# Float32r weighing in the second attention, bf16 gate spreading, a fourth key buffer and an earlier image rounding in a four-layer gated block

## What was changed

The row weights of the second attention are multiplied in three float32r products instead of one float32 product. ScalarE takes the exponential twice, once into a float32r tile (`PH`) and once into a float32 tile (`P`); VectorE writes their difference (`PL`); the context rows come once by a converting DMA (`CNH`) and once raw, and GpSimd subtracts (`CNL`). Raw keys and raw rows share one buffer, for which the two batches of a pair take turns, and the folded matrix `M` is kept in DRAM between the two halves. In a step the score comes before the weighing. In the gated experts the expert weights are split into three bf16 parts and spread by one bf16 product with 51 or 27 rows, and the weights are loaded during the layer norm before. The fourth attention has four key buffers and eight query buffers instead of three and six, its value tiles are 18 columns wide instead of 32, and its loop is unrolled by eight instead of six. In the first attention the image is rounded at steps 0, 6 and 8 instead of 4, 6 and 8, and ahead of the reading of the image before it. The unused `attention` and `attend_half` are removed.

The diff, by function, cut to its core (left out are renamings from 3 to 4, 6 to 8 and `Batch` to `Eight`, which has a loop of 8, and the counts of semaphores):

```diff
@@ layer_norm
-def layer_norm(core, src, dst, tag, finish=None):
+def layer_norm(core, src, dst, tag, finish=None, loads=None):
...
         with nc.Block() as block:
+            if loads:
+                @block.sync
+                def _(sp):
+                    loads(sp)
+
             @block.tensor
@@ make_queries
-def make_queries(core, qp, M, cq, src, scale, half):
+def make_queries(core, qp, M, cq, src, scale, half, kept):
+
     nc, ps = core.nc, core.ps
-    qmm, qa, qd_ = core.queries_made, core.queries_act, core.queries_dve
+    qmm, qa, qd_, moved = core.queries_made, core.queries_act, core.queries_dve, core.folded_moved
     nch = NCH // 2
+    flat = M[:, :, :].rearrange("p h n -> p (h n)")
     with nc.Block() as block:
+        @block.sync
+        def _(sp):
+            if half == 0:
+                sp.dma_start(kept, flat).then_inc(moved.sem, 16)
+                sp.wait_ge(moved.sem, 16)
+            else:
+                sp.dma_start(flat, kept).then_inc(moved.sem, 16)
+
         @block.tensor
         def _(pe):
+            if half:
+                pe.wait_ge(moved.sem, 32)
             with pe.Fori(0, nch) as c:
@@ attention_normed (body of VectorE)
                             copy_values(b + 1, VALUE_STEPS.index(k))
+                        if k in (0, 6, 8) and (b + 2).there():
+                            round_image(b + 2, (0, 6, 8).index(k))
                         if k - 1 in IMAGE_STEPS and (b + 2).there():
                             see_image(b + 2, IMAGE_STEPS.index(k - 1))
-                        if k in (4, 6, 8) and (b + 2).there():
-                            round_image(b + 2, (k - 4) // 2)
                         if k == PAIR_STEP and b.r % 2 == 1 and (b - 3).there():
@@ attention_wide
     N = core.sb(f"{L}_N", [KA, H, D], F32, outer)
-    M = core.sb(f"{L}_M", [D, H, KA], F32, outer)
     cq = core.sb(f"{L}_cq", [KA, H], F32, outer)
+    kept = core.nc.dram_tensor(f"{L}_folded", (D, H * KA), F32).ap()
     S = {n: core.sig(f"{L}_{n}") for n in [*WIDE, "ones_set"]}
     with outer:
-        fold_weights(core, L, M, N, cq, scale, True, 64, None)
         for half in range(2):
...
                 qp = core.sb(f"{L}_qp{half}", [DC + 8, HB, HQ], F32, ctx)
-                make_queries(core, qp, M, cq, src, scale, half)
+                with ExitStack() as c1:
+                    M = core.sb(f"{L}_M{half}", [D, H, KA], F32, c1)
+                    if half == 0:
+                        fold_weights(core, L, M, N, cq, scale, True, 64, None)
+                    make_queries(core, qp, M, cq, src, scale, half, kept)
                 attend_wide(core, f"{L}{half}", S, qp, N, bo, half, ctx)
@@ attend_wide
     CL = [sb(f"cl{s}", [DC, NK], F32R) for s in range(2)]
-    CN = [sb(f"cn{s}", [KP, KT, KA]) for s in range(2)]
+    CNH = [sb(f"cnh{s}", [KP, KT, KA], F32R) for s in range(2)]
+    CNL = [sb(f"cnl{s}", [KP, KT, KA], F32R) for s in range(2)]
     P = sb("p", [KP, 2, HQ])
-    RAW = [sb(f"raw{s}", [DC, NK]) for s in range(2)]
+    PH = sb("ph", [KP, 2, HQ], F32R)
+    PL = sb("pl", [KP, 2, HQ], F32R)
+    RAW = sb("raw", [KP, NK])
+    raw_rows = RAW[:, 0:KT * KA]
     UE = sb("ue", [KA, HQ])
...
             def raw_keys(i, s):
-                sp.dma_start(RAW[s][:, :], batch(d["ctxT"][:, 0:DC, :], i, s)
+                sp.dma_start(RAW[0:DC, :], batch(d["ctxT"][:, 0:DC, :], i, s)
                              ).then_inc(S[f"raw_in{s}"].sem, 16)
...
             def rows(i, s):
-                sp.dma_start(flat(CN[s][:, :, :]), batch(d["ctxN"], i, s)
+                sp.dma_start(raw_rows, batch(d["ctxN"], i, s)
                              ).then_inc(S[f"rows_in{s}"].sem, 16)
...
                     if nxt:
-                        sp.wait_ge(*at(f"keys_split{s}", 3 * i + 3))
+                        sp.wait_ge(*at(f"rows_split{1 - s}", i + 1 + s))
                         raw_keys(i + 1, s)
-                        sp.wait_ge(*at("weighed", 24 * i + 12 * s + 14))
+                        sp.wait_ge(*at(f"keys_split{s}", 3 * i + 5))
                         rows(i + 1, s)
...
-            for s in range(2):
-                raw_keys(0, s)
-                rows(0, s)
+            raw_keys(0, 0)
+            sp.wait_ge(*at("keys_split0", 2))
+            rows(0, 0)
+            sp.wait_ge(*at("rows_split0", 1))
+            raw_keys(0, 1)
+            sp.wait_ge(*at("keys_split1", 2))
+            rows(0, 1)
             pairs(sp, body)
...
                 pool.wait_ge(*at(f"hi_in{s}", 16 * i + 16))
-                nc.gpsimd.tensor_tensor(CL[s][:, :], RAW[s][:, :], CH[s][0:DC, :].bitcast(F32),
+                nc.gpsimd.tensor_tensor(CL[s][:, :], RAW[0:DC, :], CH[s][0:DC, :].bitcast(F32),
                                         ALU.subtract).then_inc(S[f"keys_split{s}"].sem, 1)
...
                                         ALU.subtract).then_inc(S[f"keys_split{s}"].sem, 1)
+
+            def first_rows(i, s):
+                pool.dma_start(flat(CNH[s][:, :, :]), batch(d["ctxN"], i, s)).then_inc(S[f"rows_hi_in{s}"].sem, 16)
+
+            def rest_of_rows(i, s):
+                pool.wait_ge(*at(f"rows_in{s}", 16 * i + 16))
+                pool.wait_ge(*at(f"rows_hi_in{s}", 16 * i + 16))
+                nc.gpsimd.tensor_tensor(flat(CNL[s][:, :, :]), raw_rows, flat(CNH[s][:, :, :]).bitcast(F32),
+                                        ALU.subtract).then_inc(S[f"rows_split{s}"].sem, 1)
...
             for s in range(2):
+                first_rows(0, s)
                 split_keys(0, s)
+                rest_of_rows(0, s)
             for s in range(2):
...
                 max_row(i, 1)
+                if prev:
+                    pool.wait_ge(*at("weighed", 24 * i + 2))
+                    first_rows(i, 1)
                 for s in range(2):
...
                         norm(i - 1, 1)
+                        rest_of_rows(i, 1)
                     if s == 1:
...
                     if nxt and s == 0:
+                        pool.wait_ge(*at("weighed", 24 * i + 14))
+                        first_rows(i + 1, 0)
                         max_row(i + 1, 0)
+                        rest_of_rows(i + 1, 0)
...
                 if j == 0:
-                    pe.wait_ge(*at(f"rows_in{s}", 16 * i + 16))
+                    pe.wait_ge(*at(f"rows_split{s}", i + 1))
                     pe.wait_ge(*at("u_copied", 2 * i + s + 1))
-                pe.wait_ge(*at("exped", 24 * i + n + 3))
+                pe.wait_ge(*at("p_split", 24 * i + n + 1))
                 for a in range(2):
-                    mm = nc.tensor.matmul(U[:, a, :], CN[s][:, j, :], P[:, n % 2, a * HALF:(a + 1) * HALF],
-                                          start=(j == 0), stop=(j == KT - 1))
+                    q = slice(a * HALF, (a + 1) * HALF)
+                    nc.tensor.matmul(U[:, a, :], CNH[s][:, j, :], PH[:, n % 2, q], start=(j == 0), stop=False)
+                    nc.tensor.matmul(U[:, a, :], CNH[s][:, j, :], PL[:, n % 2, q], start=False, stop=False)
+                    mm = nc.tensor.matmul(U[:, a, :], CNL[s][:, j, :], PH[:, n % 2, q], start=False,
+                                          stop=(j == KT - 1))
                 mm.then_inc(S["weighed"].sem, 1)
...
                         chunks(i + 1, k // 12, k % 12)
-                    if k % KT:
-                        weigh(i, k)
-                        aside(i, k, prev, nxt)
                     if k + 2 < 24:
...
                         score(i + 1, k - 22)
-                    if k % KT == 0:
-                        aside(i, k, prev, nxt)
-                        weigh(i, k)
+                    weigh(i, k)
+                    aside(i, k, prev, nxt)
...
                     act.wait_ge(*at("weighed", 24 * i + n + 1))
+                    nc.scalar.activation(two(PH[:, n % 2, :]), SB[n % 2], ACT.Exp)
                     nc.scalar.activation(two(P[:, n % 2, :]), SB[n % 2], ACT.Exp
...
+            def split(i, n):
+
+                dve.wait_ge(*at("exped", 24 * i + n + 3))
+                nc.vector.tensor_tensor(PL[:, n % 2, :], P[:, n % 2, :], PH[:, n % 2, :].bitcast(F32),
+                                        ALU.subtract).then_inc(S["p_split"].sem, 1)
+
             def body(i, prev, nxt, after):
...
                         chunk_max(i + 1, k // 12, k % 12)
+                    if k + 1 < 24:
+                        split(i, k + 1)
+                    elif nxt:
+                        split(i + 1, 0)
                     if k == 3 and prev:
...
                 chunk_max(0, k // 12, k % 12, True)
+            split(0, 0)
             pairs(dve, body)
@@ clipped_pass
         return core.sb(f"{L}_{n}", shape, dt, c)
-    KS = [sb(f"ks{s}", [128, PAIRS * NK + 4], BF16) for s in range(3)]
-    QS = [sb(f"qs{s}", [128, HQ + 16], BF16) for s in range(6)]
+    KS = [sb(f"ks{s}", [128, PAIRS * NK + 4], BF16) for s in range(4)]
+    QS = [sb(f"qs{s}", [128, HQ + 16], BF16) for s in range(8)]
```

(137 more changed lines are left out.)

542 lines of the change are left out of this document (21 added, 521 removed).

## The computation

```python
#: layer 1 (the second attention; the kernel folds Wq Wk^T into the queries and Wv Wo into the output)
q = (x @ Wq).reshape(B, Nq, 16, 64); k = (context @ Wk).reshape(B, Nk, 16, 64); v = (context @ Wv).reshape(B, Nk, 16, 64)
attn = softmax(einsum('bqhd,bkhd->bhqk', q, k) / sqrt(64), axis=-1)
out = einsum('bhqk,bkhd->bqhd', attn, v).reshape(B, Nq, 1024) @ Wo + bo
#: layers 1 and 2, feed-forward: top 2 of 16 (8) experts, weights in comb, with shared experts beside them
h = silu(einsum('td,edm->tem', flat, wg)) * einsum('td,edm->tem', flat, wu) * comb[:, :, None]
out = shared + einsum('tem,emd->td', h, wd)
#: layer 3 (the fourth attention), heads of 8
attn = clip(einsum('bhqd,bkhd->bhqk', q, k) * 8 ** -0.5, -10000.0, 10000.0); attn = softmax(attn, axis=-1)
#: layer 2's attention reads integer images of the context, the first of which is made during layer 0's attention
qx = clip(round(x / i_scale), -128, 127); out = einsum('...i,oi->...o', qx, qW) * (w_scale * i_scale) + b
```

## The kernel as it stood

| | |
|---|---|
| time, median of 3 | 4983.73 us (4971.25 to 4986.12) |
| profiled execution | 4962.91 us, its span 4961.3 us |
| busy over the span | TensorE 79%, weight loads 51%, VectorE 56%, ScalarE 41%, GpSimd 29% |
| first attention, 250 to 1000 us | TensorE busy 649 of 750 us, granted clock 0.92 to 0.96 |
| second attention, 1500 to 2000 us | TensorE busy 500 of 500 us, granted clock 1.00; VectorE 210, ScalarE 151, GpSimd 142 us |
| fourth attention, 4000 to 4750 us | TensorE busy 629, VectorE 660 of 750 us, granted clock 0.91 to 0.94 |
| VectorE maximum in the second attention (L1919) | 384 times, 1199 ns each |
| ScalarE exponential there (L1904) | 384 times, 917 ns each |

### Profiler output for the unedited kernel

The page is one execution under the profiler, slowest core; times in us unless marked ns, Lnnn a source line. Parts: engine busy times, 40 slices in busy tenths (PEclk is TensorE's granted clock), DMA queues, the critical chain, the costliest instruction groups (busy, mean ns, idle before and its releaser), DMA issues. The chain is left out here.

```text
span 4961.3 us, 85276 instructions
## 1 busy us (share of the span) xinstructions
PE 3898.6 (79%) x32918; PEld 2525.8 (51%) x32918; DVE 2756.8 (56%) x3246; ACT 2048.5 (41%) x2705; POOL 1450.1 (29%) x1907
## 2 busy tenths in 40 slices
PE   7388888844369999979999964299586788888885
PEld 7166556622236666636666631067332455555553
DVE  8555555542244444234444236867435889888983
ACT  7166556611012323313332314766211556556652
POOL 0354444203422332122222100022003655445510
PEclk9599999967669999979999976599787899989997
DMA  5276666534121222122222101100002555545530
GB/s 157 52 151 139 136 137 137 130 138 173 49 63 52 66 67 70 40 54 58 72 64 64 32 11 52 56 2 2 15 0 66 132 131 131 128 116 129 130 89 13
DMA packets 169355, 409.82 MB, mean 83 GB/s; under 512 B 42633, under 2 KB 71227, under 8 KB 168886
## 3 DMA queue, kind: packets, MB, share of 16 engines
q1 hardware_dynamic: 122142, 338.70, 27.1%
q0 software_dynamic: 38912, 47.06, 4.4%
q10 hardware_dynamic: 7968, 19.38, 1.5%
HBM read 232.26 MB, written 20.38 MB: 51 GB/s over the span
## 5 line engine op out<-in xcount | busy, mean ns | idle before, releaser
L1919 DVE TENSOR_REDUCE L_mp<-ps 112x2 f32<-112x1000 f32 x384 | 458.3, 1199 | 694.2 <-PE ps L1803 694.2
L1904 ACT ACTIVATE L_p<-ps 125x896 f32<-125x896 f32 x384 | 352.3, 917 | 877.4 <-PE ps L1828 804.0
L1840 PE MATMUL ps<-L_p,L_cn 125*97 125x448 f32 x1536 | 639.2, 538 | 0.0
L2555 DVE TENSOR_REDUCE L_mp<-ps 112x2 f32<-112x1000 f32 x384 | 456.8, 1194 | 112.3 <-PE ps L2356 98.6
L2520 ACT ACTIVATE L_p<-L_p 125x896 f32<-125x896 f32 x384 | 365.0, 950 | 264.9 <-DVE L_p L2572 264.1
L925 ACT ACTIVATE L_p<-ps,rk 125x896 f32<-125x896 f32 x384 | 385.8, 1005 | 194.0 <-PE ps L803 154.5
L2572 DVE SCALAR_TENSOR_TENSOR L_p<-ps,L_lb 125x896 f32<-125x896 f32 x384 | 414.8, 1081 | 26.5 <-DMA L_lb<-L_low 11.8
L1826 PE MATMUL ps<-L_qh,L_ch 97*125 97x448 f32 x768 | 401.7, 523 | 13.8 <-DMA L_qh<-L_mc 13.8
L1840 PEld LDWEIGHTS ps<-L_p,L_cn 125*97 125x97 f32 x1536 | 250.4, 163 | 205.7 <-issue 165.9
L2388 PE MATMUL ps<-L_p,L_vs 125*32 125x112 f32 x6144 | 239.2, 276 | 111.5 <-ACT L_p L2520 95.4
L2356 PE MATMUL ps<-L_ks,L_qs 96*128 96x500 bf16 x768 | 250.0, 412 | 72.5 <-DMA L_ks<-L_k_part 47.4
(11 more groups left out here) (511 smaller groups left out, 7185.7 us busy)
## 6 DMA issues: line engine op xcount, KB each, us to landing
L_ks<-L_k_part SPq DMA_DIRECT2D x288, 375.0 KB, 8.9
L_ks<-L_k_first SPq DMA_DIRECT2D x96, 375.0 KB, 6.0
moe_w<-in_L_w SPq DMA_DIRECT2D x64, 512.0 KB
L_cn<-in_ctxN SPq DMA_DIRECT2D x32, 568.4 KB
cs_ct<-in_ctxT SPq DMA_DIRECT2D x32, 562.5 KB
L_raw<-in_ctxT SPq DMA_DIRECT2D x32, 562.5 KB
L_cr<-in_ctxT POOLq DMA_DIRECT2D x32, 562.5 KB
L_ch<-in_ctxT POOLq DMA_DIRECT2D x32, 562.5 KB
```

What stands on the lines that cost most here:

```text
L1840: mm = nc.tensor.matmul(U[:, a, :], CN[s][:, j, :], P[:, n % 2, a * HALF:(a + 1) * HALF], start=(j == 0), stop=(j == KT - 1))
L1904: nc.scalar.activation(two(P[:, n % 2, :]), SB[n % 2], ACT.Exp).then_inc(S["exped"].sem, 1)
L1919: nc.vector.tensor_reduce(mp[:, 2 * k:2 * k + 2], ps[0:TT, bank:bank + 2, 0:500], AX.X, ALU.max).then_inc(S["chunk_maxed"].sem, 1)
L2555: nc.vector.tensor_reduce(mp[:, 2 * c:2 * c + 2], ps[0:TT, CB[pair], 0:500], AX.X, ALU.max).then_inc(S["chunk_maxed"], 1)
```

## Measured

Change in run time: -2.7%.

The changed kernel takes 4845.04 us (median; 4836.02 to 4848.33) against 4981.2 us before: ratio 0.9726, 95% interval 0.9706 to 0.9747, about 136 us faster. The profiled executions lie 119.2 us apart by their spans (4961.3 and 4842.1 us); that of before took 4962.91 us, less than its median. The stage table is made from those two spans.

What follows compares the result with a forecast made beforehand. The second attention was the largest term, with TensorE never resting in its steady step. Gains of 105 + 50 + 35 + 40 = 230 us gave 4984 - 230 = 4754 us, 8 times in 10 between 4690 and 4840.

Steps and rivals of the forecast that it cites:

- The second attention: Largest term: three-product float32r weighing and its start-up costs, together a net gain of about 105 us.
- steady part: Second attention's repeated step: 0.3 to 0.4 us saved a step, over 384 steps 115 to 150 us.
- start-ups: Second attention's two start-ups: shared raw buffer and folded matrix's way through DRAM lengthen them, perhaps 15 us each.
- VectorE's new subtraction: Second attention's step: perhaps 1.0 us beside a 1.20 us reduction, 2.2 us together, below the new step of about 2.85 us.
- the weighing: Second attention on TensorE: six float32r products replace four float32 passes, 1.67 us falling to 1.2 or 1.3 us.
- Two exponentials: Second attention on ScalarE: exponential taken twice, 2 x 0.92 us or 1.9 us, below the new step of about 2.85 us.
- The rival: Second attention's exponentials, subtraction and weighing in series: step 4.0 us plus hand-overs, costing 330 us, ending near 5190 us; slower 0.03.
- The first attention: TensorE waits 80.2 us for the rounded image; rounding ahead of the three readings should return 50 us.
- The fourth attention: TensorE waits 47.4 us for placed keys; with VectorE near full there, a gain of 35 us.
- The gated experts: bf16 spreading removes about 0.5 us from each of 56 chunks, early loads some 15 us: 40 us together.

## Review

### Why the prediction was right in its direction and wrong in its size

The forecast was 4754 us, 230 us faster; measured were 4845 us, 136 us faster, outside its range of 4690 to 4840. The gain that there is came from the gated experts (58 us), the fourth attention (36.5 us) and the first (22 us).

**The second attention returned 3 us instead of 105: this is the miss.** Its steady part was to gain 115 to 150 us and its start-ups to lose 30. The start-ups were sized right: before the first score product 12.0 us were added (78.1 to 90.1 us from the first query product) and between the halves 14.7 us (97.5 to 112.2 us), 26.7 us together. The steady part gained 29.5 us (halves of 630 and 615 us). With the second attention alone put back as before the whole kernel took 4853.8 us, some 10 us longer than the changed one and within the spread of the runs. Two things took the rest of the forecast gain.

- *The main cause: VectorE's new subtraction collides with GpSimd.* The forecast gave it 1.0 us beside a 1.20 us reduction, found both below the step and left out what GpSimd does meanwhile; that is the step that failed. Alone it does take 1.09 us. But it reads two tiles in SBUF, and when GpSimd is in the middle of one of its casts, subtractions or normings, it waits for the end: 3.81 us where two GpSimd operations lay back to back, 4.83 us at most, 1.36 us in the mean. Of 384 subtractions 77 took 1.18 us or more, and each of them ended 0.95 or 0.96 us after such an operation. TensorE then waits for the low part of the weights. With GpSimd's elementwise work cut to 8 columns, both exponentials kept, no subtraction took over 1.094 us, each half fell from 615 to 583 us, and the kernel took 4775.5 us. With GpSimd's key subtraction done twice each half took 630.5 us and the kernel 4882.9 us. With fills in place of nearly all of GpSimd's reading operations the halves were again 583 us. So some 65 us of the forecast gain were lost here.
- *A term sized too high.* The forecast set the weighing at 1.67 us by its record and the six products at 1.2 to 1.3 us, which is 0.37 to 0.47 us apart, and took 0.3 to 0.4 us a step. But the record of a product lasts longer than its slot: a float32r record has 0.36 us, and the next starts 0.20 us later. The slot of the weighing was about 1.5 us (the step of 3.19 us less 1.23 us for the six score products and some 0.43 us for the two of the maxima), that of the six products is 1.21 us (1667.10 to 1668.31). Weighing to weighing the undisturbed step fell by 0.30 us. Over whole halves, with GpSimd's elementwise work cut and so without collisions, the gain was 47 us in 192 steps, 0.24 us a step: 94 us, not 115 to 150.

The subtraction could have been suspected from the trace of the kernel before. There a VectorE operation on 8 columns in the same stage, which needs 171 ns, had a median of 1840 ns, and each of the 22 that took over 0.3 us ended 0.03 us after a GpSimd cast or subtraction. It reads one tile in SBUF, so it is not the subtraction's case, but a sign that the two engines hold each other up. Reductions that read PSUM never varied:

```profile
L1927 DVE TENSOR_SCALAR L_mc<-L_mu x32: 171/1840/3420, 1471.5 to 2782.2; 112x8 f32 x24, 112x8 f32<-112x8 f32 x8
```

```profile
L1919 DVE TENSOR_REDUCE L_mp<-ps x384: 1184/1200/1201, 1456.6 to 2780.6; 112x2 f32<-112x1000 f32 x192
```

The Trainium skill, "SBUF — State Buffer", section "Who interferes with whom", states that a VectorE instruction with two SBUF inputs contends with a GpSimd instruction that reads SBUF, not with one that only writes it, and that the loser blocks until the other is done. The trace and the runs agree: 1.09 us became 3.81 us beside two reading operations, and the mean stayed at 1.10 us beside fills.

**Two exponentials cost next to nothing: right.** With one exponential left out the kernel took 4832.8 us (ratio 0.971 against 0.9726). The rival, by which exponentials, subtraction and weighing run in series and the kernel ends near 5190 us, did not come about: ScalarE waits for TensorE, 422 us over the stage, so it had the room.

**The first attention: 20 to 30 us instead of 50.** The forecast read TensorE's wait for the rounded image (80.2 us at its products, 64.2 us at its loads, which overlap) and counted on 50 us of it. The rounding now goes ahead of the three readings, and the waits, products and loads together, became fewer, 112 to 56, but only 36 us shorter in sum (144.5 to 109.0): in every second batch VectorE still has two inversions of 1.55 us to do in these steps, and a rounding of 0.42 us takes 1.23 us when GpSimd norms beside it (14 times in the trace after, never in the trace before). Each of the 14 ended 0.28 us after the norming did. So GpSimd held VectorE up here too, for 11 us together, which is at most 11 us of what is missing. With the rounding alone put back the kernel took 4868.2 us instead of 4845.0, and the stage ended 19.0 us later.

**The fourth attention: 36.5 us against 35, right.** The waits for placed keys fell from 71.6 to 23.6 us (products and loads together), and its score products run over 958.6 instead of 992.5 us. The parts of this change (fourth buffer, narrower values, loop of eight) were not run apart, so which of them did it is argued from the waits and not shown. In the traces of the seven kernels that have them this stage took 1141.0 to 1158.7 us against 1181.0 before, so the gain is 22 to 40 us.

**The gated experts: 58 us against 40, too low.** The forecast put 0.5 us on each of 56 chunks and 15 us on the early loads. From first to last gate product the stages took 63.0 instead of 74.2 us and 106.8 instead of 130.2 us, 34.6 us for 56 chunks or 0.62 us each. The rest, some 23 us, lies around them: the wait for the last weights at the routing products (some 9 us in each) went, and the routing products themselves run for 3.1 instead of 5.8 us.

### What to carry to other kernels

Before a step's balance is closed with "VectorE has the room", ask which operands its new instruction reads and what GpSimd does meanwhile: here a subtraction of two SBUF tiles did not run beside a GpSimd operation that reads SBUF, and what belongs into the step is its mean, 1.36 us, and not the 1.09 us that it takes alone. GpSimd's idle time is no measure of what more work for it costs; 3.4 us more a batch cost the steady part 0.95 us a batch though it was idle for more than half of it. Look in the trace of before for VectorE instructions whose median lies far above their minimum, and see whether they end together with a GpSimd operation, as the small one did here. And take TensorE's time from start to start of its products, not from their records.

### What the hardware showed beyond the forecast

- The reductions and the elementwise operation with one operand in PSUM that stand in these rows were never held up beside GpSimd: the reduction stayed between 1.18 and 1.20 us in all 384 cases, and in the fourth attention, with GpSimd busy for about half the time, the clipping that reads PSUM and SBUF stayed between 1.03 and 1.09 us:

```profile
L2036 DVE SCALAR_TENSOR_TENSOR L_p<-ps,xn x384: 1027/1080/1093, 3770.8 to 4723.4; 125x896 f32<-125x896 f32 x192
```

- Fills held up another VectorE operation, though not the subtraction. The operation on 8 columns that reads one tile in SBUF (171 ns alone) had a median of 1840 ns in the kernel before, 172 ns with GpSimd's elementwise work cut, and 800 ns beside fills; there 18 of the 32 took over 0.3 us, and each of these ended 0.02 or 0.03 us after a fill. With the work cut and with fills:

```profile
L1384 DVE TENSOR_SCALAR L_mc<-L_mu x32: 171/172/2293, 1445.9 to 2695.6; 112x8 f32 x24, 112x8 f32<-112x8 f32 x8
```

```profile
L1378 DVE TENSOR_SCALAR L_mc<-L_mu x32: 171/800/1636, 1439.4 to 2673.9; 112x8 f32 x24, 112x8 f32<-112x8 f32 x8
```

- In the first attention one longer wait in place of two shorter ones can slow what follows. After TensorE had stood still for 2.28 us for the image, its granted clock was 0.53 (at or near the 1.2 GHz level) from 603 to 605 us and the weighing of a step took 0.97 us instead of 0.59 us; in the kernel before, two waits of 2.00 and 1.51 us at the same place left the clock at 1.00. The windows after, where the columns are the stretch, its length, busy time of TensorE, weight loads, VectorE, ScalarE and GpSimd, granted clock, DMA share and GB/s:

```profile
599.00:601.00 2.00, 0.00 (x0) 0.00 (x0) 1.97 (x4) 0.91 (x1) 1.47 (x2) 1.00 1.04 221
601.00:603.00 2.00, 1.94 (x25) 1.33 (x25) 2.00 (x5) 0.00 (x0) 2.00 (x5) 0.62 1.04 221
603.00:605.00 2.00, 2.00 (x31) 1.38 (x32) 1.97 (x5) 1.29 (x2) 1.18 (x2) 0.53 1.08 217
605.00:607.00 2.00, 2.00 (x34) 1.09 (x36) 0.36 (x1) 1.01 (x2) 2.00 (x5) 1.00 1.01 250
```

  From 250 to 980 us the granted clock was 0.95 in both kernels that round at steps 4, 6 and 8, and 0.93 or 0.94 in the six that round at 0, 6 and 8. It was not so after every wait: the mean clock of the 4 us behind it was below 0.75 after 12 of the 14 waits of 2.28 to 2.35 us for the image in the changed kernel, and after 8 of the 16 waits of 1.9 to 2.1 us in the kernel before. How much of the missing gain that is was not isolated.
